# Attention layer on one core: output projection in four single tiles over two steps, a rolled loop of exact maxima, and a split last down product

**Profiler page.** How to read it: one execution, slowest core, us unless ns; L and a number is a source line. 1 busy time by engine, 2 the same in 40 slices (tenths; PEclk the granted TensorE clock), 3 DMA queues, 4 the chain that set the end, 5 groups by cost and what they waited for, 6 DMA issues and landing times.

```text
span 622.6 us, 9957 instructions
## 1 busy us (share of the span) xinstructions
PE 607.1 (98%) x3952; PEld 257.7 (41%) x3952; DVE 386.8 (62%) x508; ACT 508.5 (82%) x583; POOL 54.6 (9%) x51
## 2 busy tenths in 40 slices
PE   8997999999999999999999999999999999999986
PEld 7892222222222322222233222222322226988965
DVE  6672000556584859595676768584859595587784
ACT  4526999999999899999988999999799996253350
POOL 6606000000000000000000000002000000102201
PEclk9997999999999999999999999999999999999997
DMA  9666892211102010101210111112010000100111
GB/s 209 120 99 80 123 116 44 33 21 24 28 10 64 10 29 10 30 6 32 48 28 9 29 22 17 27 18 58 8 29 9 7 4 9 36 20 17 35 33 34
DMA packets 36181, 24.68 MB, mean 40 GB/s; under 512 B 24930, under 2 KB 30946, under 8 KB 35538
## 3 DMA queue, kind: packets, MB, share of 16 engines
q1 hardware_dynamic: 34644, 23.22, 22.1%
q10 hardware_dynamic: 1488, 0.79, 0.5%
HBM read 6.56 MB, written 4.33 MB: 17 GB/s over the span
## 4 chain that ended last, share of the span: by engine, by line
PE 94%; DVE 2%; ACT 2%; issue 1%; POOL 0%; POOLq 0%; DVEq 0%; ACTq 0%
PE ps L1167 40%; PE ps L1141 30%; PE ps L1272 9%; PE ps L1013 5%; PE ps L1250 5%; PE ps L1191 2%; ACT probs L614 1%; PE ps L984 1%; PE ps L1208 1%; PE ps L999 1%; DVE h_lo L911 0%; DVE h L926 0%; DVE q_slot L717 0%; DVE xt_lo L669 0%; PE ps L1045 0%
## 5 line engine op out<-in xcount | busy, mean ns | idle before, releaser
L614 ACT ACTIVATE probs<-ps 128x1024 f32<-128x1024 f32 x484 | 447.9, 1132 | 31.1 <-PE ps L1141 30.8
L1167 PE MATMUL ps<-probs,v_all 128*17 128x512 f32 x1936 | 270.7, 602 | 0.4 <-ACT probs L614 0.4
L1141 PE MATMUL ps<-q_slot,k_stack 51*128 51x512 f32 x1024 | 213.3, 475 | 4.0 <-DVE q_slot L717 2.7
L1141 PEld LDWEIGHTS ps<-q_slot,k_stack 51*128 51x128 f32 x1024 | 89.4, 184 | 246.5 <-ACT probs L614 227.8
L835 DVE SCALAR_TENSOR_TENSOR poly<-poly,mant 128x1024 f32<-128x1024 f32 x84 | 102.9, 1225 | 2.9
L756 DVE COPY attn_q<-ps 128x512 f32<-128x512 f32 x16 | 11.1, 692 | 137.5 <-PE ps L1167 137.5
L633 ACT ACTIVATE sg<-ps,sgate_c 128x512 f32<-128x512 f32 x32 | 22.1, 689 | 48.6 <-PE ps L1272 48.6
L1167 PEld LDWEIGHTS ps<-probs,v_all 128*17 128x17 f32 x1936 | 33.6, 95 | 67.1 <-issue 56.2
L820 DVE TENSOR_SCALAR bits<-ps 128x1024 int32<-128x1024 f32 x28 | 34.3, 1225 | 40.9 <-PE ps L1141 40.5
L1250 PE MATMUL ps<-wd,h_hi 128*128 128x256 f32 x128 | 33.5, 299 | 3.0 <-DVE h_lo L911 3.0
L839 DVE SCALAR_TENSOR_TENSOR poly<-poly,bits 128x1024 f32<-128x1024 f32 x28 | 34.3, 1225 | 2.9
(11 more groups left out here) (93 smaller groups left out, 393.8 us busy)
## 6 DMA issues: line engine op xcount, KB each, us to landing
q_slot<-qy SPq DMA_DIRECT2D x64, 64.0 KB
k_stack<-k_part SPq DMA_DIRECT2D x12, 256.0 KB
at_dram<-attn_q SPq DMA_DIRECT2D x64, 34.0 KB
at<-at_dram SPq DMA_DIRECT2D x8, 272.0 KB, 3.0
q_slot<-qy SPq DMA_DIRECT2D x64, 32.0 KB
x_tok<-in_L_attn_X SPq DMA_DIRECT2D x14, 128.0 KB, 6.1
k_stack<-k_part SPq DMA_DIRECT2D x12, 128.0 KB
out<-out_tmp SPq DMA_DIRECT2D x12, 128.0 KB, 2.2
```

Source lines behind the costliest of these rows:

```text
L614: nc.scalar.activation(probs[:, n % HALVES, :, :].rearrange("p a b -> p (a b)"), ps[:, 2 * ring:2 * ring + 2, :].rearrange("p a b -> p (a ...
L1141: last = nc.tensor.matmul(ps[:, 2 * ring + half, :], k_stack[s % QUADS][base:base + ROWS, p, kt * P:(kt + 1) * P], q_slot[slot][base:base ...
L1167: last = nc.tensor.matmul(ps[32 * hh:32 * hh + VW, ACC, :], v_all[:, tiles[hh // 2], NQ * (s % QUADS) + hh, :], prob, start=(kt == 0), sto ...
```

**Starting point.**

| quantity | value |
|---|---|
| time, median of 3 runs | 622.37 us |
| profiled execution: its own time, its span | 624.36 us, 622.6 us |
| busy: PE, ACT, DVE, POOL | 607.1, 508.5, 386.8, 54.6 us |
| last exponential of ScalarE starts | 513.7 us |
| ScalarE's exponentials: idle for score tiles, 115 to 500 us | 14.5 us in 33 waits |
| the same, 165 to 195 us (no projection in it) | 0.3 us in 2 waits |
| the same, 252 to 280 us (both transposes in it) | 0.4 us in 2 waits |
| TensorE waiting for an exponential, whole span | 227.8 us in 374 waits |
| one transposing group of four (128 x 128), in attention | 0.66 us |
| polynomial, one tile: 8 operations of VectorE | 1.23 + 0.69 + 0.69 + 4 x 1.22 + 1.22 us |
| granted clock, 115 to 600 us; 600 us to the end | 1.00; 0.76 |

**Computes.**

```python
Q, K, V = X @ Wq + bq, X @ Wk + bk, X @ Wv + bv          # split into 16 heads of 16
scores  = einsum('bhqd,bhkd->bhqk', q, k) / sqrt(16)
out     = einsum('bhqk,bhkd->bhqd', softmax(scores), v)
out     = out.transpose(0, 3, 2, 1).reshape(b, s, 256)    # columns dim-major
x = layernorm(X + out @ Wo + bo)
gate = silu((x @ w_gate) * s_gate)                        # int8 weights
up   = (x @ w_up) * s_up
x = layernorm(x + ((gate * up) @ w_down) * s_down)
```

**Modification.** It has five parts. Each chunk's projection is issued as four single row tiles of four matmuls, behind units 7 and 15 of the second and third step of the next chunk, where it was two pairs of tiles behind units 5 and 11 of the second. The norm and the transposes follow one step later each; the transposes of the third chunk go to the feed-forward part. The two tiles of the polynomial are 4 and 11 in every step. The branch with exact maxima is a loop over row tiles with its own copy of a query tile. The last chunk's down products are done for the first two parts of h in all four row tiles, then part by part for each row tile; ScalarE scales row tiles 0 to 2, whose stores are all issued by SyncE.

```diff
         def poly_tiles(s):
-            if s < 2:
-                return []
-            return [4, 10] if s > QUADS and s % QUADS else [3, 9]
+            return [] if s < 2 else [4, 11]
...
-            behind = {3: 8, 4: 9, 9: 14, 10: 15}
+            behind = {4: 9, 11: 15}
...
+        def out_bank(c, b):
+            return FFN_BANK if c < LAST else 1 + 2 * b
+        def turn_bank(c, ko):
+            return FFN_BANK if c < LAST - 1 else 2 * ko
...
             for i in range(TPC):
-                sp.wait_ge(tail_ready, i + 1)
-                for d in range(2):
+                if i < TPC - 1:
+                    sp.wait_ge(tail_normed, i + 1)
+                else:
+                    sp.wait_ge(tail_ready, 1)
+                for d in range(CH if i < TPC - 1 else 2):
                     sp.dma_start(out_view[LAST, d, :, i, :], out_tmp[UW * d:UW * (d + 1), i, :]).then_inc(stored, 16)
...
-            for i in range(TPC):
-                act.wait_ge(tail_ready, i + 1)
-                for d in range(2, CH):
-                    act.dma_start(out_view[LAST, d, :, i, :], out_tmp[UW * d:UW * (d + 1), i, :]).then_inc(stored, 16)
+            act.wait_ge(stored, 16 * CH * LAST)
+            for i in range(TPC - 1):
+                act.wait_ge(tail_mean, i + 1)
+                nc.scalar.activation(out_tmp[:, i, :], r_tmp[:, i, :], ACT.Identity, scale=rstd[:, i:i + 1],
+                                     bias=neg_mean[:, i:i + 1]).then_inc(tail_normed, 1)
+            act.wait_ge(tail_ready, 1)
+            for d in range(2, CH):
+                act.dma_start(out_view[LAST, d, :, TPC - 1, :], out_tmp[UW * d:UW * (d + 1), TPC - 1, :]
+                              ).then_inc(stored, 16)
...
-                stage = s % QUADS if c >= 0 else 0
-                if stage == 1:
+                stage = s % QUADS
+                if c >= 0 and stage == 1:
                     scale_attn(c)
-                if stage == 2:
+                if c >= 0 and stage == 2:
+                    ln1_add(c, 0)
+                if c >= 0 and stage == 3:
+                    ln1_add(c, 1)
                     ln1_stats(c)
-                if stage == 3:
-                    ln1_parts(c, 0)
+                if c >= 1 and stage == 0:
+                    ln1_parts(c - 1, 0)
                 if tiles:
                     exponentials(tiles[0])
-                if stage == 1:
-                    ln1_add(c, 0)
-                if stage == 2:
+                if c >= 0 and stage == 3:
                     ln1_scale(c)
-                if stage == 3:
-                    ln1_parts(c, 1)
+                if c >= 1 and stage == 0:
+                    ln1_parts(c - 1, 1)
                 if tiles:
                     exponentials(tiles[1])
-                if stage == 1:
-                    ln1_add(c, 1)
...
                 if c == 0:
+                    ln1_parts(LAST - 1, 0)
+                    ln1_parts(LAST - 1, 1)
                     scale_attn(LAST)
...
-            def tail_norm(i):
+            def tail_mean_of(i):
                 dve.wait_ge(tail_rstd, i + 1)
-                nc.vector.tensor_scalar(out_tmp[:, i, :], r_tmp[:, i, :], mean_var[:, i, 0:1], rstd[:, i:i + 1],
-                                        ALU.subtract, ALU.mult).then_inc(tail_ready, 1)
+                nc.vector.scalar_tensor_tensor(neg_mean[:, i:i + 1], mean_var[:, i, 0:1], -1.0, rstd[:, i:i + 1],
+                                               ALU.mult, ALU.mult).then_inc(tail_mean, 1)
             tail_stats(0)
-            dve.wait_ge(stored, 16 * CH * LAST)
             for i in range(1, TPC):
                 tail_stats(i)
-                tail_norm(i - 1)
-            tail_norm(TPC - 1)
+                tail_mean_of(i - 1)
+            i = TPC - 1
+            dve.wait_ge(stored, 16 * CH * LAST)
+            dve.wait_ge(tail_rstd, TPC)
+            nc.vector.tensor_scalar(out_tmp[:, i, :], r_tmp[:, i, :], mean_var[:, i, 0:1], rstd[:, i:i + 1],
+                                    ALU.subtract, ALU.mult).then_inc(tail_ready, 1)
...
-                        pe.wait_ge(gen_loaded, (c * QUADS + quad + 1) * QUERY)
-                        for i in range(NQ * TPC):
-                            hh, t = i // TPC, i % TPC
+                        with pe.Fori(0, TPC) as t:
+                            pe.wait_ge(gen_tile, ((c * QUADS + quad) * TPC + t) * 2 + 2)
+                            for hh in range(NQ):
...
-                if c >= 0 and s % QUADS == 1 and kt in (5, 11):
-                    project_out(c, kt // 11)
-                if c >= 0 and s % QUADS == 3 and kt in (1, 6):
-                    turn_y(c, kt // 6)
+                c, stage = s // QUADS - 1, s % QUADS
+                if c >= 0 and stage in (1, 2) and kt in (7, 15):
+                    project_out(c, 2 * (stage - 1) + kt // 15)
+                if c >= 1 and stage == 0 and kt in (1, 7):
+                    turn_y(c - 1, kt // 7)
...
-                if m == MT - 1 and c == LAST - 1:
-                    turn_y(LAST, 0)
-                    turn_y(LAST, 1)
+                if m == MT - 1 and c in (0, LAST - 1):
+                    turn_y(LAST if c else LAST - 1, 0)
+                    turn_y(LAST if c else LAST - 1, 1)
...
-            pe.wait_ge(h_ready, CH * MT)
             pe.wait_ge(down_free, 2 * LAST)
+            for m in range(EVEN):                     # EVEN = 2
+                pe.wait_ge(h_ready, LAST * MT + m + 1)
+                for i in range(TPC):
+                    down_tile(m, i)
             for i in range(TPC):
-                for m in range(MT):
+                for m in range(EVEN, MT):
+                    if i == 0:
+                        pe.wait_ge(h_ready, LAST * MT + m + 1)
                     last = down_tile(m, i)
                 last.then_inc(down_psum, 1)
```

More of the change, by code:

```diff
@@ L150, in layer_program @@
         attn_q = [place(f"attn_q{i}", [P, HD, UW], f32, at + 29 * KB + 2 * KB * i) for i in range(2)]
+        q_tile = place("q_tile", [P, 2, P], f32r, at + 24 * KB)
         xt_hi = place("xt_hi", [P, KO, S], f32r, at)
@@ L193, in layer_program @@
         gen_loaded = sem("gen_loaded")
+        gen_tile = sem("gen_tile")
         gen_scores = sem("gen_scores")
@@ L246, in layer_program @@
         tail_rstd = sem("tail_rstd")
+        tail_mean = sem("tail_mean")
+        tail_normed = sem("tail_normed")
         tail_ready = sem("tail_ready")
@@ L259, in layer_program @@
         LAST = CH - 1
-        def late_bank(c, i, first):
-            return FFN_BANK if c < LAST else first + 2 * i
+        EVEN = 2
+        def out_bank(c, b):
+            return FFN_BANK if c < LAST else 1 + 2 * b
+        def turn_bank(c, ko):
+            return FFN_BANK if c < LAST - 1 else 2 * ko
         QK = [(c, k) for c in range(CH) for k in (0, 2, 1, 3)]
@@ L736, in _ @@
                 with dve.Fori(0, STEPS) as s:
+                    dve.wait_ge(gen_loaded, (s + 1) * QUERY)
                     for i in range(NQ * TPC):
+                        t, hh = i // NQ, i % NQ
+                        if hh == 0:
+                            for at in (0, HALF):
+                                nc.vector.tensor_copy(q_tile[at:at + ROWS, :, :],
+                                                      q_slot[0][at:at + ROWS, :, t * P:(t + 1) * P].bitcast(f32)
+                                                      ).then_inc(gen_tile, 1)
                         dve.wait_ge(gen_scores, s * NQ * TPC + i + 1)
-                        nc.vector.reduce_max(row_max[:, bass.ds(s, 1), i], ps[:, 4 * (i % 2):4 * (i % 2) + 4, :]
-                                             .rearrange("p a b -> p (a b)"), AXX).then_inc(gen_max, 1)
+                        nc.vector.reduce_max(row_max[:, bass.ds(s, 1), hh * TPC + t],
+                                             ps[:, 4 * (i % 2):4 * (i % 2) + 4, :].rearrange("p a b -> p (a b)"), AXX
+                                             ).then_inc(gen_max, 1)
                 dve.wait_ge(gen_turned, TPC)
@@ L768, in ln1_add @@
             def ln1_add(c, b):
-                bank = late_bank(c, b, 1)
+                bank = out_bank(c, b)
                 dve.wait_ge(wo_psum, 2 * c + b + 1)
@@ L799, in ln1_parts @@
             def ln1_parts(c, ko):
-                bank = late_bank(c, ko, 0)
+                bank = turn_bank(c, ko)
                 dve.wait_ge(yt_psum, KO * c + ko + 1)
@@ L1090, in _ @@
                     for quad in range(QUADS):
-                        pe.wait_ge(gen_loaded, (c * QUADS + quad + 1) * QUERY)
-                        for i in range(NQ * TPC):
-                            hh, t = i // TPC, i % TPC
[L1094 to L1102, removed]
+                        with pe.Fori(0, TPC) as t:
+                            pe.wait_ge(gen_tile, ((c * QUADS + quad) * TPC + t) * 2 + 2)
+                            for hh in range(NQ):
+                                base, p = HALF * (hh % 2), hh // 2
```

(50 more changed lines are left out.)

**After the run.** Faster: a run takes 1.5% less time than it did.

| quantity | before | after |
|---|---|---|
| time, median (lowest to highest) | 621.93 us (621.24 to 624.33) | 612.66 us (611.74 to 614.36) |
| ratio after / before, 95% interval | | 0.985 [0.982, 0.988] |
| profiled execution: its own time, its span | 624.36, 622.6 us | 611.91, 610.1 us |
| ScalarE's first exponential starts | 50.44 us | 47.08 us |
| first gate product of the feed-forward part, in the chain that ended last | 515.98 us | 506.20 us |

The kernel is 9.3 us faster by the medians, 1.5%. The two traces differ by 12.5 us: the execution that was traced before took 2.4 us more than the median of its kernel, the one after 0.75 us less. Between the marks of the table the traces give, each as after minus before: start -3.36 us, attention (first exponential to first gate product) -6.42, feed-forward +0.84, tail -3.56; the sum is -12.5.

What follows compares the result with a forecast made beforehand. The prediction took ScalarE to set the pace in attention, with TensorE gaining back only 0.2 us a unit. Its sum was 622.4 - 5.3 + 1.2 - 3.3 = 615.0 us, range 611.0 to 619.0.

Steps and rivals of the forecast that it cites:

- Attention: Attention part: shorter projection blocks away from the polynomial tiles cut ScalarE's extra waiting from 9.8 to 4.5 us, gaining 5.3.
- the ring of score tiles: Attention: score tiles kept ahead for ScalarE cover some 0.75 us of the 0.92 us a polynomial tile skips ahead.
- Feed-forward: Feed-forward part: the third chunk's transposes move where TensorE has no slack, 2 x 0.6 us, a loss of 1.2 us.
- Tail: Last chunk's down products and norms: first tile about 3.4 us sooner, net gain 3.3 us.
- The mechanism: Last down products: two parts of h done early fill TensorE's idle 2.99 us, so the clock should not fall.
- The giveback: Kernel's end: tile 2's normalisation follows tile 3's statistics and SyncE issues its four stores first, giving back 1.4 us.
- The branch, the step that failed: Exact-maxima code before attention: it isn't executed, so shortening it gains nothing, or a few tenths of a us.
- The way to slower: Attention: the product using polynomial tile 11 late by 1 us in each of 14 steps, 629 us; slower chance 0.03.

Runs made afterwards that it cites:

- the projection part: Kernel before with only the new places of projection, norms, transposes and polynomial tiles: 618.93 us, ratio 0.9948.
- the tail alone: Kernel before with only the last chunk's split down products and ScalarE's scaling of row tiles: 620.61 us, ratio 0.9971.

**Why the prediction was right on the time, and where its sum was off.**

The prediction was 615.0 us with a range of 611 to 619, a sum of four terms: 5.3 us gained in attention, 1.2 lost in the feed-forward part, 3.3 gained in the tail, and nothing or a few tenths from the branch that isn't executed. The measured time was 612.66 us against 621.93, ratio 0.985 [0.982, 0.988]. Put alone into the kernel before, the projection part gave 3.6 us, the branch 3.4 and the tail 2.0, together 9.0 of the 9.3 us. Each of these is uncertain by 1.3 to 1.5 us (its 95% interval), so that the sum comes so close is luck in part. Two causes of about equal size carry most of the gain: TensorE no longer stands still for some 3 us behind the skipped branch, and ScalarE waits 5.3 us less for score tiles, of which the feed-forward part takes 0.84 back.

**Attention, right in mechanism and size.** The prediction said that ScalarE sets the pace, that a polynomial tile empties the ring of score tiles, that TensorE refills it at 0.2 us a unit, and that a block of projection is free only as far as the ring is full. It forecast 5.3 us less waiting. The traces show 14.5 us before and 9.2 after. Length and place were tried separately, each without the new branch and tail. Short blocks away from the polynomial tiles left 9.0 us of waits and took 618.93 us; blocks of the old length in such places left 12.1 us and took 621.19; short blocks right behind those tiles left 13.9, with a time equal to before (ratio 1.0006). The full gain needs both.

**Feed-forward, right in direction.** The transposes of the third chunk were to cost 1.2 us there, since TensorE has no slack. The stretch from the first gate product to the tail grew from 86.99 to 87.83 us, so 0.84.

**Tail, too large by a third or more.** The mechanism held. TensorE's idle 2.99 us is filled, the granted clock stays at 1.00 (2.4 GHz) through all the down products, where it fell to 0.50 (1.2 GHz) before, and VectorE's first row tile begins 3.57 us into the tail instead of 6.81. "TensorE: Matmul & The Clock Gate" of the Trainium skill ("Wait — 56ns, not 53.3ns?") states a start-to-start of N / 1.2 GHz for the slow level and N / 2.4 GHz plus some 2.5 ns for the fast one. For these 256 columns that gives, as an estimate, 213 and 109 ns; the trace has 0.21 us before, in agreement, and 0.12 us after, a little above. VectorE's spacing came out at 1.7 us a tile, better than the 1.85 forecast. The giveback is there too: from the start of the last norm to the end of the span it takes 4.92 us instead of 3.39, since SyncE still has the stores of row tile 2 to issue; 1.4 us was forecast, 1.5 measured. What failed is the size: the sum put 3.3 us, from the one traced execution, in which the clock was low for longer than in the other traces. Of six traces with the old tail that one has it at 19.6 us and five at 18.5 to 18.6; two with the new one have 16.1 each. That is 2.5 us, and the tail alone gave 2.0 [interval of its ratio 0.9949 to 0.9992].

**The branch, the step that failed.** "Isn't executed: nothing, or a few tenths" took skipped code to be free. Rolled up alone, it gave 619.19 us against 622.57, ratio 0.9943 [0.9922, 0.9964]. In all five traces with the long body on TensorE, the first score tile comes 2.7 to 3.1 us after the last V product; in all three with a shorter one there is no such gap. Halving the body on TensorE alone (618.74 us against 621.58, ratio 0.9944) did as much as rolling it up on both engines, so it is TensorE's own stop and not in proportion to the length. More than the stop itself came back: from 50 to 60 us the granted clock was 0.66 before and 1.00 with the branch alone rolled up, and ScalarE's waits for score tiles between 52 and 115 us fell from 1.5 to 0.2 us. That these waits come from the lower clock is argued from the traces, not tried. "Runtime: NRT & Kernel Launch" of the Trainium skill (Instruction fetch mechanics) says that a taken branch whose target is not in the current two-page window "forces a DMA fetch of the target page before execution can continue". The all-or-nothing gap agrees with that. That TensorE waits for a fetch is not shown: the one instruction packet fewer (32 against 33) may come from the shorter program alone. Nor does any run show whether the length of the body decides or where the code behind it comes to lie; a skipped body of 256 matmuls had the stop, and one of 128 had none. The rows for this stood in the trace of before: a weight load that waited 2.9 us for "issue", and a first score tile of which the profile says that it waited for a VectorE write, though with the branch rolled up it starts 0.7 us ahead of that write. The prediction read neither.

**The way to slower did not occur.** The product that uses polynomial tile 11 comes six units after it. In the trace after, TensorE has no wait for a polynomial tile between 115 and 500 us.

The terms that were missed point both ways: the branch adds some 3 us to the gain, the tail takes 1.3 off, attention and feed-forward together came out half a microsecond lower. The sum was 7.4 and 9.3 was measured: the total was nearer than its parts because two misses offset a third, and that is luck.

**What to carry to other kernels.**

Side work on the engine that feeds a ring should be cut to pieces no longer than the slack that the ring has at that unit; where another engine takes a tile out of turn, the ring is empty for a few units, and the same piece costs twice as much there. Code that is never run can still cost time where it is jumped over: look at the first instruction behind a skipped body, and when another engine waits there for this engine's sequencer and its own wait is put down to "issue", shorten the body (a loop, or less unrolling) until its gap is gone. When a term rests on a stretch with a lowered clock, read it in more than one execution before it goes into a sum.

**What the runs showed of the hardware.**

- A skipped branch body of 256 matmuls on TensorE held it up by 2.7 to 3.1 us; bodies of 128 and 64 matmuls did not, in one trace and two.
- From 50 to 60 us, behind that stop, the granted clock was 0.50 to 0.66 in the five traces that have it, 1.00 in the two kernels where only the branch was shortened, and 0.83 in the kernel after.
- After an idle 3 us in the tail the granted clock was 0.50 and then 0.53 in one execution (3 us stretches), and 0.67 and 0.76 in another with the same tail. The old tail took 19.6 and 18.6 us in them.
- Of 31 executions of the kernel before on one chip, the 14 with a mean granted clock of 0.993 took 620.6 to 622.3 us and the 11 with 0.983 to 0.987 took 623.6 to 625.4 us. The traced one, with 0.986, took 624.36 us.
